# Attention over the heads of a token: tiles taken in pairs, and the first sum moved from VectorE to TensorE

### Which function is being tuned?

```python
q = x @ Wq + bq
kv = (x @ Wdown + bdown) @ Wup + bup
q = q.reshape(B, T, 16, 8)
k, v = jnp.split(kv.reshape(B, T, 16, 16), 2, axis=-1)
q, k = apply_rope(q), apply_rope(k)
att = jnp.einsum('bthd,btgd->bthg', q, k) / jnp.sqrt(jnp.float32(8))
att = jax.nn.softmax(att, axis=-1)
out = jnp.einsum('bthg,btgd->bthd', att, v).reshape(B, T, D)
return out @ Wout + bout          # then x = x + ga * this
```

### What does the change do?

Two tiles go through the softmax at once (16 pairs). The first products are laid out with the feature outermost, and the sum over the 8 features is made on PE: eight matmuls with the identity as weights, each 512 wide, accumulate into one PSUM bank. DVE's maximum, shift, denominators, second sum and scale act on a pair at once. POOL takes 11 and 10 of the 16 heads of the two products, DVE 5 and 6. The bias of q goes into the ones-row of the k weights, that of the output into an ACT step that also applies the gate. The weights are loaded during the norm ahead of the stage.

```diff
-    POOL1, POOL2 = 13, 13
+    POOL1, POOL2 = 11, 10
+    PAIRS = KT // 2
...
+        adaln(c, 1, SA, CA, weights)
...
-        qkv_ps = psum("qkv_ps", [P, 2, 4, P])
-        lat_ps, y_ps, o_ps, sum_ps = (psum(n, [P, TILE]) for n in ("lat_ps", "y_ps", "o_ps", "sum_ps"))
-        sc_ps = psum("sc_ps", [P, 2, TILE])
+        qk_ps, v_ps = psum("qk_ps", [P, 2, 2, 2, P]), psum("v_ps", [P, 3, TILE])
+        sc_ps, y_ps, lat_o_ps = (psum(n, [P, TILE]) for n in ("sc_ps", "y_ps", "lat_o_ps"))
...
+        def product1(eng, q_of, m, i, h0, h1):
+            shape = [P, HD, h1 - h0, HEADS]
+            q_of = q_of[:, h0 * HD:h1 * HD].rearrange("p (h d) -> p d h", d=HD)
+            return eng.tensor_tensor(pr1[:, m % 2, :, i, h0:h1, :], q_of.unsqueeze(3).to_broadcast(shape),
+                                     kd[:, m % 3, i, :, :].unsqueeze(2).to_broadcast(shape), ALU.mult)
...
+                def project(m):
...
+                    if m >= 2:
+                        pe.wait_ge(qkv_ready, m - 1)
+                        pe.wait_ge(share1, 2 * (m - 1))
+                    if m >= 3:
+                        pe.wait_ge(share2, 2 * (m - 2))
+                        pe.wait_ge(on_ready, m - 2)
+                    for i in range(2):
+                        n = 2 * m + i
+                        to, here = qk_ps[:, m % 2, i, :, :], lat[:, u % 2, (2 * half + i) * P:(2 * half + i + 1) * P]
+                        nc.tensor.matmul(to[:, 0, :], c.h_t[:, n * P:(n + 1) * P], wq[:, :], start=True, stop=False,
+                                         skip_group_check=True)
+                        nc.tensor.matmul(to, here, wk[:, :, :], start=False, stop=True, skip_group_check=True)
+                        mm = nc.tensor.matmul(v_ps[:, m % 3, i * P:(i + 1) * P], here, wv[:, :], start=True, stop=True)
+                    mm.then_inc(qkv_mm, 1)
+
+                def scores(m):
+                    pe.wait_ge(pool1, 2 * m + 2)
+                    pe.wait_ge(share1, 2 * m + 2)
+                    if m:
+                        pe.wait_ge(e_ready, m)
+                    for d in range(HD):
+                        mm = nc.tensor.matmul(sc_ps[:, :], c.ident[:, :],
+                                              pr1[:, m % 2, d, :, :, :].rearrange("p i h g -> p (i h g)"),
+                                              start=(d == 0), stop=(d == HD - 1))
+                    mm.then_inc(red1, 1)
...
+                scores(0)
+                for m in range(PAIRS + 2):
+                    if m + 2 < PAIRS:
+                        project(m + 2)
+                    if m + 1 < PAIRS:
+                        scores(m + 1)
+                    if m % 2 and (m + 3) // 2 < NT:
+                        latent((m + 3) // 2)
+                    if 1 <= m <= PAIRS:
+                        turn_back(m - 1)
+                    if m % 2 and m >= 3:
+                        out(m // 2 - 1)
...
+                def gated(u):
+                    act.wait_ge(o_mm, u + 1)
+                    nc.scalar.activation(lat_o_ps[:, :], lat_o_ps[:, :], ACT.Identity, bias=c0[:, u:u + 1],
+                                         scale=c.mod[:, 1, GA, u:u + 1]).then_inc(o_ready, 1)
...
                 first(0)
-                for n in range(KT):
-                    if n + 1 < KT:
-                        first(n + 1)
-                    second(n)
+                for m in range(PAIRS):
+                    if m + 1 < PAIRS:
+                        first(m + 1)
+                    second(m)
...
+                def sum_of(m):
+                    return v_ps[:, m % 3, 2 * P:4 * P].rearrange("p (x d) -> p x d", d=HD)
...
                 own1(0)
-                for n in range(KT + 1):
-                    if n < KT:
-                        reduce1(n)
-                        if n + 1 < KT:
-                            own1(n + 1)
-                        maximum(n)
-                        shift(n)
-                    if n:
-                        reduce2(n - 1)
-                        scale(n - 1)
-                    if n < KT:
-                        own2(n)
-                        denominators(n)
+                own1(1)
+                for m in range(PAIRS + 1):
+                    if m < PAIRS:
+                        maximum(m)
+                        shift(m)
+                    if m:
+                        reduce2(m - 1)
+                        scale(m - 1)
+                    if m < PAIRS:
+                        own2(m)
+                        denominators(m)
+                    if m + 2 < PAIRS:
+                        own1(m + 2)
+                    if m % 2 == 0 and m >= 4:
+                        add(m // 2 - 2)
```

More of the change, by code:

```diff
@@ L1278, in stage_head_attention @@
     nc, ins = c.nc, c.ins
-    POOL1, POOL2 = 13, 13
-    NQ = TILE // P
+    POOL1, POOL2 = 11, 10
+    PAIRS = KT // 2
     with ExitStack() as s:
@@ L1289, in sem @@
             return s.enter_context(nc.semaphore(f"h1_{name}"))
-        wq, wkv = sb("wq", [P, P]), sb("wkv", [33, 2, P])
-        bq, bout, one = sb("bq", [1, P]), sb("bout", [1, P]), sb("one", [1, TILE])
+        wq, wk, wv = sb("wq", [P, P]), sb("wk", [33, 2, P]), sb("wv", [33, P])
         wdown, wo = sb("wdown", [P, 32]), sb("wo", [P, P])
-        lat = sb("lat", [33, 2, TILE])
-        qk, vd = sb("qk", [P, 3, 2, P]), sb("vd", [P, 3, HD, HEADS])
-        pr1, pr2 = sb("pr1", [P, 2, HEADS, HEADS, HD]), sb("pr2", [P, 2, HEADS, HD, HEADS])
@@ L1297, in stage_head_attention @@
-        e = sb("e", [P, 2, HEADS, HEADS])
-        mx, den, rden = sb("mx", [P, HEADS]), sb("den", [P, HEADS]), sb("rden", [P, 2, HEADS])
-        on, y = sb("on", [P, 2, P]), sb("y", [P, 2, TILE])
-        qkv_ps = psum("qkv_ps", [P, 2, 4, P])
-        lat_ps, y_ps, o_ps, sum_ps = (psum(n, [P, TILE]) for n in ("lat_ps", "y_ps", "o_ps", "sum_ps"))
-        sc_ps = psum("sc_ps", [P, 2, TILE])
-        (loaded, set_, lat_mm, lat_ready, qkv_mm, qkv_ready, pool1, share1, red1, max_done, s_ready, e_ready, pool2,
-         share2, den_done, rden_done, red2, on_ready, turned, y_ready, o_mm, x_ready) = (sem(n) for n in (
-             "loaded", "set", "lat_mm", "lat_ready", "qkv_mm", "qkv_ready", "pool1", "share1", "red1", "max_done",
-             "s_ready", "e_ready", "pool2", "share2", "den_done", "rden_done", "red2", "on_ready", "turned", "y_ready",
-             "o_mm", "x_ready"))
@@ L1309, in scores_of @@
[L1309 to L1318, removed]
@@ L1320, in product2, with weights @@
-        def product2(eng, v, n, h0, h1):
+        loaded, set_ = sem("loaded"), sem("set")
+        def weights(sp):
+            for dst, name in ((wq[:, :], "h1_wq"), (wk[:, :, :], "h1_wk"), (wv[:, :], "h1_wv"), (wdown[:, :], "h1_wdown"),
+                              (wo[:, :], "h1_wo")):
+                sp.dma_start(dst, ins[name]).then_inc(loaded, 16)
+            sp.wait_ge(loaded, 16 * 5)
+        adaln(c, 1, SA, CA, weights)
+        lat = sb("lat", [33, 2, TILE])
+        q, kd, vd = sb("q", [P, 3, 2, P]), sb("kd", [P, 3, 2, HD, HEADS]), sb("vd", [P, 3, 2, HD, HEADS])
@@ new lines, in stage_head_attention @@
+        pr1, pr2 = sb("pr1", [P, 2, HD, 2, HEADS, HEADS]), sb("pr2", [P, 2, 2, HEADS, HD, HEADS])
+        e = sb("e", [P, 2, 2, HEADS, HEADS])
+        mx, den, rden = sb("mx", [P, 2 * HEADS]), sb("den", [P, 2 * HEADS]), sb("rden", [P, 2, 2 * HEADS])
+        on, y, c0 = sb("on", [P, 2, 2, P]), sb("y", [P, 2, TILE]), sb("c0", [P, NT])
+        qk_ps, v_ps = psum("qk_ps", [P, 2, 2, 2, P]), psum("v_ps", [P, 3, TILE])
+        sc_ps, y_ps, lat_o_ps = (psum(n, [P, TILE]) for n in ("sc_ps", "y_ps", "lat_o_ps"))
@@ new lines, in stage_head_attention, with rows @@
+        (lat_mm, lat_ready, qkv_mm, qkv_ready, pool1, share1, red1, max_done, s_ready, e_ready, pool2,
+         share2, den_done, rden_done, red2, on_ready, turned, y_ready, o_mm, o_ready, x_ready) = (sem(n) for n in (
+             "lat_mm", "lat_ready", "qkv_mm", "qkv_ready", "pool1", "share1", "red1", "max_done",
+             "s_ready", "e_ready", "pool2", "share2", "den_done", "rden_done", "red2", "on_ready", "turned", "y_ready",
+             "o_mm", "o_ready", "x_ready"))
+        def rows(ap):
+            return ap.rearrange("p (x g) -> p x g", g=HEADS)
@@ L1322, in product2 @@
+        def product1(eng, q_of, m, i, h0, h1):
[3 more added lines that the diff above has]
+                                     kd[:, m % 3, i, :, :].unsqueeze(2).to_broadcast(shape), ALU.mult)
+        def product2(eng, v_of, m, i, h0, h1):
             shape = [P, h1 - h0, HD, HEADS]
-            return eng.tensor_tensor(pr2[:, n % 2, h0:h1, :, :], e[:, n % 2, h0:h1, :].unsqueeze(2).to_broadcast(shape),
-                                     v.unsqueeze(1).to_broadcast(shape), ALU.mult)
+            return eng.tensor_tensor(pr2[:, m % 2, i, h0:h1, :, :],
+                                     e[:, m % 2, i, h0:h1, :].unsqueeze(2).to_broadcast(shape),
```

(191 more changed lines are left out.)

### What did one profiled run look like?

The page is one execution under the profiler, slowest core; times in us unless marked ns, Lnnn a source line. Parts: engine busy times, 40 slices in busy tenths (PEclk is TensorE's granted clock), DMA queues, the critical chain, the costliest instruction groups (busy, mean ns, idle before and its releaser), DMA issues. The chain is left out here.

```text
span 2524.0 us, 31564 instructions
## 1 busy us (share of the span) xinstructions
PE 1892.3 (75%) x11422; PEld 1137.2 (45%) x11489; DVE 1448.0 (57%) x2089; ACT 875.1 (35%) x1571; POOL 1071.7 (42%) x684
## 2 busy tenths in 40 slices
PE   5888888765999455558881498879715799878799
PEld 3333333222359222227661266679702466537554
DVE  0589898996641688876452365623225466635134
ACT  2655556432321311133230333535404245354221
POOL 0768686860000588851656333154275112011320
PEclk9899999998985555566895699679957799876799
DMA  4434333431000000002242100212221566413011
GB/s 166 140 127 143 126 142 127 148 119 68 1 1 1 3 0 0 1 0 84 73 84 57 31 1 1 100 44 66 48 53 45 126 156 164 112 34 133 25 60 59
DMA packets 100376, 181.14 MB, mean 72 GB/s; under 512 B 18105, under 2 KB 66117, under 8 KB 96030
## 3 DMA queue, kind: packets, MB, share of 16 engines
q1 hardware_dynamic: 89921, 158.09, 19.8%
q0 software_dynamic: 10304, 21.04, 3.7%
HBM read 139.87 MB, written 38.90 MB: 71 GB/s over the span
## 5 line engine op out<-in xcount | busy, mean ns | idle before, releaser
L2991 POOL TENSOR_TENSOR ma_dbu<-ma_dtu,ma_bsb 128x1024 f32<-128x1024 f32 x128 | 300.9, 2357 | 116.6 <-DVE ma_state L3029 116.5
L3029 DVE TENSOR_TENSOR_SCAN ma_state<-ma_da_ps,ma_dbu 128x1024 f32<-128x1024 f32 x128 | 292.2, 2283 | 65.6 <-ACT ma_da_ps L2838 65.2
L2706 PE MATMUL ma_y_ps<-ma_hc,ident 128*128 128x512 f32 x512 | 246.8, 604 | 1.1 <-DVE ma_hc L3038 1.1
L1317 POOL TENSOR_TENSOR h_pr<-h_qk 128x1664 f32<-128x1664 f32 x32 | 117.5, 3673 | 305.2 <-ACT h_vd L1398 305.2
L2838 ACT ACTIVATE ma_da_ps<-ma_dt,ma_a 128x512 f32<-128x512 f32 x256 | 169.4, 685 | 164.8 <-DVE ma_state L3029 164.5
L554 POOL DMA_INDIRECT m_got<-slots_back,m_index x128 | 121.5, 949 | 107.2 <-ACTq L549 68.8
L3038 DVE TENSOR_TENSOR ma_hc<-ma_state,ma_c_ps 128x1024 f32<-128x1024 f32 x128 | 156.2, 1220 | 16.1 <-PE ma_c_ps L2691 10.7
L2448 DVE TENSOR_REDUCE L3a_neg<-L3a_mx_ps 128x4 f32<-128x512 f32 x128 | 88.0, 688 | 100.5 <-PE L3a_mx_ps L2279 100.3
L591 PE MATMUL m_c_tr_ps<-ident,m_both 128*128 128x128 f32 x64 | 17.8, 435 | 159.7 <-DVE m_both L578 159.7
L2706 PEld LDWEIGHTS ma_y_ps<-ma_hc,ident 128*128 128x128 f32 x512 | 98.7, 193 | 84.9 <-issue 64.5
L2691 PE MATMUL ma_c_ps<-ma_bc,ma_pick 96*128 96x512 bf16 x256 | 78.7, 389 | 73.2 <-DVE ma_hc L3038 73.1
(11 more groups left out here) (408 smaller groups left out, 4494.2 us busy)
## 6 DMA issues: line engine op xcount, KB each, us to landing
ma_bsb<-ma_b_rows SPq DMA_DIRECT2D x128, 512.0 KB, 3.6
m_w<-in_m_w SPq DMA_DIRECT2D x6, 2048.0 KB, 12.5
slots_back<-m_out SPq DMA_DIRECT2D x38, 256.0 KB, 2.4
L3a_q<-L_q_parts SPq DMA_DIRECT2D x48, 192.0 KB
L3a_k<-L_k_parts SPq DMA_DIRECT2D x48, 192.0 KB
L_out<-L3a_o_sb SPq DMA_DIRECT2D x32, 256.0 KB, 3.5
slots_sent<-r_rows SPq DMA_DIRECT2D x24, 256.0 KB, 2.5
spread<-zeros SPq DMA_DIRECT2D x4, 1024.0 KB, 10.1
```

The lines of the kernel that those rows point to most:

```text
L1317: return eng.tensor_tensor(pr1[:, n % 2, h0:h1, :, :], q.unsqueeze(2).to_broadcast(shape), k.unsqueeze(1).to_broadcast(shape), ALU.mult)
L2706: mm = nc.tensor.matmul(y_ps[:, t, :], c.ident[:, :], hc[:, n % 2, part_of(t)], start=False, stop=(j % NS == NS - 1))
L2991: tt(dbu[:, n % 3, :], dtu[:, h, :], bsb[:, n % 4, :], ALU.mult).then_inc(S["dbu_ready"], 1)
L3029: nc.vector.tensor_tensor_scan(state[:, n % 2, :], da_of(n).rearrange("p t n -> p (t n)"), dbu[:, n % 3, :], 0.0, ALU.mult, ALU.add).then_ ...
```

### How long did it take before?

| what | value |
|---|---|
| time, median of 3 runs | 2514.82 us (2510.89 to 2519.37) |
| the profiled execution: time / span | 2525.91 us / 2524.0 us |
| POOL's first products (L1317): first start, last start, 32 tiles | 844.1 us, 1094.6 us: 8.08 us a tile |
| POOL's products, each tile | 3673 ns (L1317) and 3680 ns (L1323), 1664 elements each |
| DVE's two sums, each tile | 2248 ns (L1467) and 2283 ns (L1486), 2048 elements each |
| DVE's own products, each tile | 557 ns and 543 ns, 384 elements each |
| bias of q by matmul (L1350) / bias of the output (L1366) | 24.6 us / 14.5 us busy in the stage, on PE |

### What was expected?

A DVE-PE loop was taken to bound the stage: 6.2 + 7.2 + 2.7 = 16.1 us a pair at full clock, as before. Clock losses of 15 to 50 us against a few us saved gave 2536 us, range 2506 to 2595 us.

### What happened to the run time?

The kernel now needs 2.4% more time.

The changed kernel takes 2575.59 us (median, 2574.79 to 2576.04) beside 2515.19 us for the kernel before in the same runs: a ratio of 1.024, 95% interval 1.0222 to 1.0258, so slower by about 60 us. The two profiled executions differ by 50 us (spans 2574.1 and 2524.0 us); that of before took 2525.9 us, in the upper part of what this kernel does from run to run (2513 to 2534 us in 16 runs beside the experiments), so the traces show some 10 us less of a difference than the medians do. Nearly all of the 50 us lies in the stage: POOL's first product starts at 844.9 us (844.1 before), and the last addition to `x_t` starts at 1164.2 us (1115.4 before). From the one to the other the stage takes 319.3 us, against 271.3 us before: 48 us more.

A forecast was written before the change was run, and what follows sets the result against it.

The forecast's parts named there:

- the direction: Whole kernel: slower at chance 0.64, within 0.3% at 0.16, faster at 0.20.
- the loop: In the stage, DVE's maximum, shift, second sum, scale, then PE's projections and scores follow without overlap: 16.1 us a pair.
- Bounds of busy time: In the stage, by busy time alone some 6 us a tile would do, but the new order closes a loop.
- The sum at full clock: Per pair in the stage: DVE 6.2 us, scores 7.2, projections 2.7, together 16.1 us, or 8.05 us a tile.
- The way that was named to a faster kernel: Clock stays full, DVE's part shorter than scaled: a pair takes 15 us, the kernel about 2497 us; faster 0.20.
- the price of the clock: In the stage, a clock that rises and falls costs 1 to 4 us in most pairs, 15 to 50 us in all.
- a pair at half clock throughout: In the stage, scores about 14 us and projections about 5.4 us make a pair 26 us, the kernel about 2660 us.
- The gain at the start of the stage: Early weight loads save a few us at the stage's start.

### Why the forecast had the direction and the loop right, and the size wrong

**The main cause.** The change took work off DVE and POOL, yet made the stage slower, because it put DVE's softmax steps and PE's matmuls into one line, and because PE came out of its pause in that line at half clock. DVE ran maximum, shift, second sum and scale for 6.36 us while PE waited; PE then ran projections and scores while DVE waited. At full clock the line is 6.36 + 2.43 + 7.17 = 15.96 us for a pair of tiles, hardly better than 2 x 8.08 = 16.2 us before. As it ran, PE came out of each pause at half clock and rose some 9 us later, so that projections and scores took 4.57 and 9.56 us: 20.49 us. Thirteen pairs at 4.5 us are some 59 us. Measured were 60 us more by the medians (2515.2 to 2575.6 us) and 48 us more for the stage in the traces (271.3 to 319.3 us); so at full clock throughout, by an estimate from these rows, the stage would have been some 11 us shorter than before (its first and last intervals took only 9.4 and 9.6 us). The line took the gain, and the clock made the loss.

**Bounds of busy time.** It was said that by busy time some 6 us a tile would do, and that the order would not let it. The second half held: POOL was busy only 54% and DVE 52% of the stage. When VectorE's second sum and scale were put ahead of the maximum, nothing else changed, the kernel took 2496.9 us, 79 us less than the changed one and 0.8% less than the kernel before. A pair then took 13.8 us, less than the 15.96 us which the line takes even at full clock, so the overlap is worth something beyond the clock (whose mean over the pairs rose as well, from 0.74 to 0.87). That is 6.9 us a tile, not the 6 us of busy time. Neither the eight wide matmuls nor the new shares of the products were the fault.

**The sum at full clock.** Forecast 16.1 us a pair (DVE 6.2, projections 2.7, scores 7.2); measured 15.96. Scaling DVE's rows to twice the elements with one fixed share saved was within 0.2 us. At half clock the projections were put at 5.4 us, and took 4.57. The way that was named to a faster kernel, a full clock and a DVE part shorter than scaled, did not open: DVE's part was 6.36 us, not shorter than 6.2 us.

**The step that failed: the price of the clock.** The forecast saw that the clock would rise and fall, and put it at 1 to 4 us in most pairs, 15 to 50 us in all, with 21 us as its centre. It was 4.5 to 5 us in 13 of 15 intervals. The two sums it rested on were at hand: a pair at half clock throughout was put at 26 us, and at full clock at 16 us, so each pair stood between 0 and 10 us. Where between them was set by how long PE stays at half clock after each pause; the forecast gave no row for this, and its 1 to 4 us take it as short. The trace shows about 9 us: all projections and the first five or six of sixteen records of the scores. When unused matmuls of 512 columns filled the pause, the granted clock rose from 0.74 to 0.90 and the kernel took 2531.9 us, 44 us less with more work; every middle burst then began at full clock, and where the clock held to the end, a pair took 16.0 us. Of the 48 us between the two profiled runs, 34 lie in the stage (285.4 us instead of 319.3 us) and the rest in other layers, which the matmuls did not touch. So 34 us of the stage's 48 us are shown to be the clock by a run that changed nothing else; that it is all of them rests on the rows above.

The Trainium skill's page "TensorE: Matmul & The Clock Gate", section "HAM oscillation — how this bites in real kernels", tells of a matmul kernel whose TensorE waits for data between bursts, falls to half rate in each wait and starts each burst cold. The trace agrees, with VectorE in the place of the DMA: 13 intervals of 20.5 to 21.0 us, each with the 256-wide projection at 1.22 us instead of 0.70 us.

**The gain at the start of the stage.** A few us were expected from loading the weights during the norm. It did not come: POOL's first product started at 844.9 us, against 844.1 us before, though the layer ahead had ended 1.3 us earlier (its last addition to `x_t` started at 811.9 us, 813.2 us before).

**What stays open.** Whether the pause alone lowers the clock, or the narrow projections too: with the pause filled the clock still fell in 11 of 13 bursts, in seven of them within the projections. That was not separated. And the traces hold 50 of the 60 us: the profiled run of the kernel before, at 2525.9 us, was longer than its median. In which layer the other 10 us lie is not shown.

### What carries over to other kernels?

Before work is moved to an idle engine, write down, for each engine's program, which wait stands ahead of which instruction, and follow the circle once round: here DVE's sum for the last pair stood behind a wait for the next pair's scores, and two engines at 52% and 75% busy took turns. Swapping two lines turned a loss of 2.4% into a gain of 0.8%, so look for such a circle before judging the move itself, and follow the new circle also after a swap (putting the scores ahead of the projections closed another, by way of POOL). When TensorE pauses once in each turn, price its next burst by rows at half clock first, and by rows at full clock only for what is left (here 9 us were at half clock, 4.5 us of them lost). And when a run comes out as expected, look whether its stage did too: with the pause filled, 34 us came from the stage and 14 us from layers that nobody had changed.

### What did the runs show of the hardware that was not expected?

- After a pause of 3.5 to 6.4 us TensorE, which had been at full clock, began at half clock and came back to full after 9 to 10 us of unbroken work, of which the first 4.6 us were projections 128 and 256 wide (999.56 to 1009.2 us in the trace). This was so in all 13 pauses.
- With unused matmuls in the pause, TensorE busy 93% of the time and pauses of about 1 us in most pairs, every burst began at full clock, but in 11 of 13 the clock fell a little later: in one, the two 256-wide projections took 0.70 us and then 1.22 us.
- POOL's time for an element changed with the layout: the first products took 2.21 ns an element before (3673 ns for 1664) and 1.92 ns in the new layout (2710 ns for 1408); the second products, whose layout stayed, 2.21 and 2.25 ns (3680 ns for 1664, 2878 ns for 1280). The number of elements changed as well, so that the layout is the reason was not tested by itself.
